# First attention of a two-block adaLN kernel: q's 72 operand rows from one broadcast transfer per half, k's from three transfers of 24 rows, out of two scratches in other orders

## The chip, the cores and the metric

One Trainium2 chip, all 8 cores. Each core works on one of the 8 sequences and exchanges nothing with the others. The metric is the device time in microseconds of the slowest core.

## The reference, cut to what matters

Each core takes one sequence of 512 tokens by 128 features through two adaLN blocks: attention with 16 heads of 8 features and a mixture of 8 experts; then a second attention with 4 heads of 128, and six layers of windowed attention with a gated feed-forward. The change lies in the first attention:

```python
q = _rope(proj(Wq, bq)); k = _rope(proj(Wk, bk)); v = proj(Wv, bv)   # (16 heads, 512 tokens, 8)
scores = jnp.einsum('bhtd,bhsd->bhts', q, k) / scale
attn = jax.nn.softmax(scores, axis=-1)
out = jnp.einsum('bhts,bhsd->bhtd', attn, v)
```

## The kernel before, in words

The stages stand one after the other: `prelude` (L193, the first norm and the weights' transposes), `attention0` (L328), `norms_and_mix` (L691), `experts_stage` (L751), the second attention, and the six layers (`la_` names), which take the larger part of the time. Between stages all engines meet.

`attention0` needs fp32 scores from bf16 matmuls. DVE's `split` (L597) cuts the rotated q and k (128 partitions = 16 heads x 8 features, by 512 tokens) each into three bf16 parts that sum to the fp32 value. A score is then a sum over 8 features and 3 x 3 pairs of parts, so over 72 rows: `KR = NP * NP * HD0 = 72`. The tile `qs` (printed as `a_stacked`) holds for each of the 16 heads 72 rows of q and 72 rows of k with 512 tokens; row p of q and row p of k must belong to the same feature, and all nine pairs of parts must occur. Three more rows (`KM = 75`) carry ones on k's side and the negated row maxima on q's side.

The rows are made through DRAM. `spill` (L380) writes the three parts to a scratch, one transfer of 128 KB for each part as soon as DVE has made it, and then waits until all three have landed (L384). `lay` (L386) reads them back into `qs`, in two halves of the heads: `HEADS[0]` is heads 0 to 3 (4 KB a row), `HEADS[1]` is heads 4 to 15 (12 KB a row). Before the change each half of q and each half of k takes three transfers of 24 rows. For q, transfer i lays part i three times (a broadcast over a leading dimension of 3, then 8 features); for k each transfer lays all parts by all features.

The order of the queues is written out by hand:

- SP (L413): the rows of ones; `spill` of q; `lay` of q's first half; a wait until k's first half has landed (L419); `lay` of q's second half; then, for each group of four heads, three small transfers of the maxima's rows (L424); then the weights of the next stage (`loads`).
- ACT (L572 to L574): `spill` of k; `lay` of k's first half; `lay` of k's second half; then its exponentials.
- PE: the projections, values and modulation (L432 to L300), then 64 steps of `largest` (L479; matmul L487), one per head and 128 queries. Steps 0 and 16 wait for both tensors' rows of that half (L483). DVE takes each step's row maximum (`maximum`, L625) out of three PSUM banks, and after every 16 steps splits the maxima (`split_maxima`, L628). From step 24 on PE also makes `scores` (L504), with the maxima's rows as part of the operands, ACT takes the exponentials (L558), and PE weighs the values (`weighted`, L520).

Of the kernel before, what the change touches and what calls it, by code (L numbers as in the profile page):

```python
# [8 lines left out]
BF16 = mybir.dt.bfloat16  # L9
# [7 lines left out]
B, T, D = 1, 512, 128  # L17
# [8 lines left out]
H0, HD0 = 16, 8  # L26
# [301 lines left out]
def attention0(core, loads, load_mask):  # L328
# [8 lines left out]
    nc, S = core.nc, core  # L337
# [3 lines left out]
    sm = {n: core.sem("a0_" + n) for n in names}  # L341
# [4 lines left out]
    GS = GH * TT  # L346
    NP = 3
    KR = NP * NP * HD0
# [6 lines left out]
    score_bank += [n % RING for n in range(LAG)]  # L355

    HEADS = [slice(0, GH), slice(GH, H0)]
    stacked = [[core.sem(f"a0_stacked_{'qk'[x]}{part}") for part in range(2)] for x in range(2)]
    with ExitStack() as ctx:
        ta, tb, qk, rest = (core.sb(ctx, "a0_" + n, [P, 2, T]) for n in ("ta", "tb", "qk", "rest"))  # L360
        pt = core.sb(ctx, "a0_pt", [P, NPT, T])
        scratch = nc.dram_tensor("a0_scratch", (2, NP, HD0, H0, T), BF16, kind="Internal").ap()
        parts = core.sb(ctx, "a0_parts", [P, 2, NP, T], BF16)
        ones = core.sb(ctx, "a0_ones", [NP, T], BF16)
        qs = core.sb(ctx, "a0_stacked", [P, 2, H0, T], BF16)
# [14 lines left out]
        def spill(eng, x, spilled):  # L380
            for i, step in enumerate((2, 4, 5)):
                eng.wait_ge(sm["parts_step"], 5 * x + step)
                eng.dma_start(scratch[x, i].rearrange("d h t -> h d t"), parts[:, x, i, :]).then_inc(sm[spilled], 16)
            eng.wait_ge(sm[spilled], 16 * NP)  # L384

        def lay(eng, x, part):  # L386

            heads = HEADS[part]  # L390
            for i in range(NP):
                to = qs[NP * HD0 * i:NP * HD0 * (i + 1), x, heads, :]
                rows = scratch[x].rearrange("i d h t -> i d (h t)")[:, :, T * heads.start:T * heads.stop]
                if x == 0:
                    rows = rows[i:i + 1].broadcast_to([NP] + list(rows.shape[1:]))
                to = to.rearrange("p h t -> p (h t)")
                eng.dma_start(to, rows).then_inc(stacked[x][part], 16)

        with nc.Block() as block:
            def head_of(n):  # L400
# [4 lines left out]
            @block.gpsimd  # L405
            def _(pool):
                pool.memset(vv[:, :, :, :].rearrange("p c h m -> p (c h m)"), 0.0).then_inc(sm["zeroed"], 1)
                pool.wait_ge(sm["zeroed"], 1)
                load_mask(pool)
                pool.memset(vv[:, :, :, HD0:HD0 + 1].rearrange("p c h m -> p c (h m)"), 1.0).then_inc(sm["zeroed"], 1)  # L410

            @block.sync
            def _(sp):  # L413
                sp.wait_ge(sm["ones_set"], 1)
                sp.dma_start(qs[KR:KM, 1, :, :], ones[:, :].unsqueeze(1).broadcast_to([NP, H0, T])).then_inc(sm["ones_ready"], 16)
                spill(sp, 0, "spilled_q")
                lay(sp, 0, 0)

                sp.wait_ge(stacked[1][0], 16 * NP)  # L419
                lay(sp, 0, 1)  # L420
                for g in range(NG):
                    sp.wait_ge(sm["rows_taken"], g + 1)
                    for i in range(NP):
                        sp.dma_start(qs[KR + i:KR + i + 1, 0, GH * g:GH * (g + 1), :],  # L424
                                     mb[GH * i:GH * (i + 1), g % 2, :]).then_inc(sm["rows_ready"], 16)

                loads(sp)

            @block.tensor
            def _(pe):  # L430
# [48 lines left out]
                def largest(n):  # L479
                    if n % NS in (0, GS):  # L480

                        for x in range(2):
                            pe.wait_ge(stacked[x][n // GS], NP * 16)  # L483
                    if n >= MAXB:

                        pe.wait_ge(sm["max_ready"], n - MAXB + 1)
                    pe.matmul(ring[:, n % MAXB, :], qs[0:KR, 0, n // TT, P * (n % TT):P * (n % TT) + P],  # L487
                              qs[0:KR, 1, n // TT, :], start=True, stop=True).then_inc(sm["score_done"], 1)
# [45 lines left out]
                for step in range(NS + LAG):  # L534
                    if step < NS:
                        largest(step)
                    n = step - LAG
                    if n >= 0:
                        scores(n)
                        if n % QB == QB - 1 and n > QB:  # L540
                            weighted(n // QB - 1)
                        if n % GS == 7 and n > GS:
                            turn_out(n // GS - 1)
                    if step >= GS and step % GS == 2 and step // GS <= NG:
                        turn_maxima(step // GS - 1)
# [6 lines left out]
            def _(act):  # L552
# [13 lines left out]
                def copy_out(g):  # L566
# [3 lines left out]
                    act.activation(os_[:, g % 2, :], og[:, g % 2, :], ACT.Identity).then_inc(sm["o_ready"], 1)  # L570

                spill(act, 1, "spilled_k")  # L572
                lay(act, 1, 0)
                lay(act, 1, 1)  # L574
                for step in range(GS, NS + LAG):
# [384 lines left out]
def ffn0(core, A, C, attention, layers):  # L960
# [5 lines left out]
    with ExitStack() as ctx:  # L966
# [25 lines left out]
        def load_small(pool):  # L992
# [4 lines left out]
            layers.load_mask(pool, C)  # L997

        attention0(core, loads, load_small)
        norms_and_mix(core, gb, gains, mix_w, mix_b, mix_loaded)  # L1000
        experts_stage(core, attention, later_loads, cast, rw, b1, b2, low, router_loaded, w1, w2)
# [1132 lines left out]
```

## Time and profile before

| | us |
|---|---|
| Three timed runs | 719.9, 725.69, 781.23; median 725.69 |
| The profiled execution's own time | 717.17 |
| Its span, slowest core (core 2) | 715.2 |
| Spans of the 8 cores | 708.3 to 715.2 |

The profile is of one execution of all cores; its rows are of core 2 unless another is named. Times are microseconds from the start of the core's span. PE is the matmul engine, PEld its weight loads, SPq and ACTq the queues of SP and ACT in which transfers are issued. "idle before" is the time in which an engine had nothing to do ahead of an instruction, with what ended it. In the tables by windows, PEclk is the granted TensorE clock as a share of full speed (0.50 is 1.2 GHz, 1.00 is 2.4 GHz), and the DMA share is the mean busy share of the core's 16 DMA engines.

### The profile page before, as it was taken

The numbers are of one execution on the slowest core, as the hardware profiler recorded it, in microseconds if no ns is written. First come the engines' busy times: TensorE is split into PE (matmuls) and PEld (weight loads), VectorE is DVE, ScalarE is ACT, GpSimd is POOL, SyncE is SP. The second block draws the span as 40 slices with busy tenths as digits, with TensorE's granted clock in tenths as the row PEclk, the third lists the DMA queues.
The fourth block names the chain that finished last, engine by engine and source line by source line (L and its number), as shares of the span: only waits on it lengthen the run. The fifth ranks groups of instructions, "written<-read, shape, count | busy, mean of one in ns | idle before, by whom it ended". The sixth has DMA issues, their size and how long they took to land.

```text
span 715.2 us, 14623 instructions; the slowest of 8 cores (708.3 to 715.2 us)
## 1 busy us (share of the span) xinstructions
PE 630.7 (88%) x5619; PEld 415.8 (58%) x5622; DVE 482.5 (67%) x841; ACT 464.8 (65%) x823; POOL 348.9 (49%) x233
## 2 busy tenths in 40 slices
PE   4458998699979756999999999999999999999984
PEld 3202222344439625777777777777777777777772
DVE  2656751431056587879797979797979797979733
ACT  3003666454452227888888888888888888888862
POOL 2200000002101259858685878587858785868630
PEclk8655899899999989999999999999999999999998
DMA  4440005374000000104010601070107010401010
GB/s 121 86 108 8 1 2 171 101 214 152 0 0 2 0 1 10 37 1 137 3 45 2 196 3 46 1 196 2 46 2 196 2 46 1 105 1 46 1 46 15
DMA packets 31301, 38.52 MB, mean 54 GB/s; under 512 B 12699, under 2 KB 23713, under 8 KB 30321
## 3 DMA queue, kind: packets, MB, share of 16 engines
q1 hardware_dynamic: 29577, 35.12, 17.6%
q10 hardware_dynamic: 792, 1.84, 1.1%
q0 software_dynamic: 864, 0.63, 0.7%
q8 instruction: 45, 0.74, 0.4%
q14 instruction: 23, 0.19, 0.1%
HBM read 27.35 MB, written 1.05 MB: 40 GB/s over the span
## 4 chain that ended last, share of the span: by engine, by line
PE 45%; ACT 8%; issue 7%; POOL 4%; DVE 1%; ACTq 0%; DVEq 0%; POOLq 0%
PE la_wide_banks L1525 11%; PE la_banks L1585 7%; PE la_banks L1556 7%; PE la_banks L1598 6%; PE la_banks L1564 6%; PE la_banks L1542 5%; ACT la_qb L1785 2%; ACT L1856 2%; ACT la_ff_gate L1864 1%; PE la_banks L1615 1%; PE la_banks L1609 1%; POOL la_qkn L1725 1%; ACT la_kt L1796 1%; POOL la_t L1715 1%; ACT la_pn L1811 1%
## 5 line engine op out<-in xcount | busy, mean ns | idle before, releaser
L1525 PE MATMUL la_wide_banks<-la_wqkv,xa 128*128 128x512 f32 x192 | 92.0, 603 | 7.7 <-POOL la_vn L1752 5.8
L1733 POOL TENSOR_TENSOR la_pr<-la_pr,la_max 128x512 f32<-128x512 f32 x48 | 61.0, 1270 | 74.3 <-DVE la_max L1933 74.3
L1715 POOL TENSOR_TENSOR la_t<-la_t 128x1024 f32<-128x1024 f32 x36 | 85.2, 2367 | 23.6 <-DVE la_t L1911 23.4
L1725 POOL TENSOR_TENSOR la_qkn<-la_t,la_rn 128x1024 f32<-128x1024 f32 x48 | 91.9, 1914 | 2.0
L1739 POOL TENSOR_TENSOR la_pn<-la_pn,la_rsum 128x768 f32<-128x768 f32 x48 | 70.6, 1472 | 18.0 <-DVE la_rsum L1940 16.5
L1830 ACT ACTIVATE la_pt<-la_banks 96x512 f32<-96x512 f32 (+1 forms) x96 | 53.1, 592 | 17.0 <-PE la_banks L1564 17.0
L1811 ACT ACTIVATE la_pn<-la_pr 64x512 f32<-64x512 f32 x96 | 60.2, 628 | 4.6 <-POOL la_pr L1733 3.5
L1906 DVE TENSOR_TENSOR la_t<-la_wide_banks,la_cs 128x1024 f32<-128x1024 f32 x48 | 58.1, 1210 | 5.4 <-ACT la_sq L1763 5.1
L1911 DVE TENSOR_TENSOR la_t<-la_wide_banks,la_cs 128x512 f32<-128x512 f32 x96 | 61.3, 680 | 0.0
L1938 DVE TENSOR_REDUCE la_sum<-la_pn 128x8 f32<-128x768 f32 x48 | 45.6, 950 | 22.4 <-ACT la_pn L1811 21.6
L1888 DVE TENSOR_REDUCE la_ss_floored<-la_sq 128x16 f32<-128x1024 f32 x48 | 58.3, 1214 | 0.7
L1556 PE MATMUL la_banks<-la_kt,la_qb 128*64 128x64 f32 x1536 | 52.5, 224 | 7.0 <-ACT la_kt L1796 6.2
L1556 PEld LDWEIGHTS la_banks<-la_kt,la_qb 128*64 128x64 f32 x1536 | 48.3, 138 | 17.0 <-ACT la_kt L1796 13.3
L1564 PE MATMUL la_banks<-square,la_pn 128*96 128x128 f32 (+1 forms) x384 | 55.2, 277 | 3.2 <-POOL la_pn L1739 2.3
L625 DVE TENSOR_REDUCE a_max<-a_ring 128x1 f32<-128x512 f32 x64 | 40.3, 684 | 26.1 <-PE a_ring L487 26.1
L1785 ACT ACTIVATE la_qb<-la_banks 64x512 f32<-64x512 f32 x96 | 56.6, 589 | 1.9 <-PE la_banks L1542 1.0
L877 POOL MEMSET rt_parts<- 128x384 f32 x1 | 0.4, 418 | 117.2 <-POOLq L702 117.2
L1564 PEld LDWEIGHTS la_banks<-square,la_pn 128*96 128x96 f32 (+1 forms) x384 | 43.1, 135 | 23.0 <-issue 17.7
L1763 ACT ACTIVATE la_sq<-la_wide_banks 128x1024 f32<-128x1024 f32 x48 | 49.2, 1024 | 9.5 <-PE la_wide_banks L1525 8.8
L1542 PE MATMUL la_banks<-square,la_qkn 128*128 128x128 f32 x384 | 51.3, 276 | 4.3 <-POOL la_qkn L1725 4.3
L1525 PEld LDWEIGHTS la_wide_banks<-la_wqkv,xa 128*128 128x128 f32 x192 | 33.4, 194 | 33.4 <-issue 24.4
L1542 PEld LDWEIGHTS la_banks<-square,la_qkn 128*128 128x128 f32 x384 | 42.9, 140 | 15.2 <-issue 7.5
(265 smaller groups left out, 1243.6 us busy)
## 6 DMA issues: line engine op xcount, KB each, us to landing
la_wqkv<-in_L_ffn_Wqkv SPq DMA_DIRECT2D x6, 1536.0 KB, 8.1
la_vp<-la_vn SPq DMA_DIRECT2D x24, 256.0 KB, 3.3
la_wo<-in_L_ffn_Wo SPq DMA_DIRECT2D x6, 512.0 KB
la_vp<-la_vn SPq DMA_DIRECT2D x24, 128.0 KB, 2.4
moe_w<-in_L_ffn_w SPq DMA_DIRECT2D x1, 2048.0 KB, 12.1
la_w<-in_L_ffn_W SPq DMA_DIRECT2D x6, 341.0 KB
a_stacked<-a_scratch ACTq DMA_DIRECT2D x3, 288.0 KB
a_stacked<-a_scratch SPq DMA_DIRECT2D x3, 288.0 KB
```

What stands on the lines that cost most here:

```text
L1525: mm = pe.matmul(to[:, half, :], x, me.wqkv[:, w, at:at + BANK], start=True, stop=True)
L1542: tr = pe.transpose(to[:, P * j:P * j + P], qkn[:, m, at:at + P], S.ident[:, :])
L1556: mm = pe.matmul(to[r:r + HALF, HALF * p:HALF * p + HALF], qb[:, n % 2, p, w, :], kt[:, p, at:at + 2 * WIN], start=True, stop=True, skip_g ...
L1564: tr = pe.transpose(to[0:keys, P * j:P * j + P], pn[:, (2 * n + u) % 4, NPAIR // 2 * v + j, 0:keys], S.ident[:, :])
L1715: pool.tensor_tensor(t1[:, m, :], t1[:, m, :], t2[:, m, :], ALU.add).then_inc(sem["rotated"], 1)
L1725: pool.tensor_tensor(qkn[:, m, :].rearrange("p (h d) -> p h d", h=H2), t1[:, m, :].rearrange("p (h d) -> p h d", h=H2), rn[:, m, :].unsque ...
L1733: pool.tensor_tensor(pr[:, u, :, :], pr[:, u, :, :], mx[:, i, :].unsqueeze(2).broadcast_to([P, NPAIR, 2 * WIN]), ALU.subtract).then_inc(se ...
L1739: pool.tensor_tensor(pn[:, i, :, keys], pn[:, i, :, keys], rs[:, i, :].unsqueeze(2).broadcast_to([P, NPAIR, 3 * WIN]), ALU.mult).then_inc( ...
L1785: ins = act.activation(qb[r, n % 2, 4 * g:4 * g + 4, :, WIN * half:WIN * half + WIN], mid[r, j, :].rearrange("p (a w t) -> p a w t", a=4, ...
L1811: ins = act.activation(pn[r, i, :, at:at + 2 * WIN], pr[r, u, :, :], ACT.Exp, scale=QK_SCALE)
L1888: dve.tensor_reduce(floored[:, m, :, 0], sq[:, m, :].rearrange("p (h d) -> p h d", h=H2), AX_X, ALU.add).then_inc(sem["raw_sums"], 1)
L1911: ins = dve.tensor_tensor(to2[:, :, to], raw[:, :, other], cs[:, w, 1, i, m, to].unsqueeze(1).broadcast_to([P, H2, hd]), ALU.mult)
```

## The change

q's scratch keeps its order in memory (part, feature, head, token), k's gets the order feature, part, head, token. For each half, q's 72 rows now come from one transfer: 24 source rows (part, feature), each read three times in succession (the broadcast is now the inner dimension of the source), so row p of q is part p/24, feature (p/3) mod 8. k's 72 rows still come from three transfers, each of all 24 source rows, now in the order feature, part. The waits on q's semaphores count one transfer instead of three (`LAYS`).

```diff
--- before.py
+++ after.py
@@ -355,11 +355,13 @@
     score_bank += [n % RING for n in range(LAG)]
 
     HEADS = [slice(0, GH), slice(GH, H0)]
+    LAYS = [1, NP]
     stacked = [[core.sem(f"a0_stacked_{'qk'[x]}{part}") for part in range(2)] for x in range(2)]
     with ExitStack() as ctx:
         ta, tb, qk, rest = (core.sb(ctx, "a0_" + n, [P, 2, T]) for n in ("ta", "tb", "qk", "rest"))
         pt = core.sb(ctx, "a0_pt", [P, NPT, T])
-        scratch = nc.dram_tensor("a0_scratch", (2, NP, HD0, H0, T), BF16, kind="Internal").ap()
+        scratch = [nc.dram_tensor("a0_scratch_q", (NP, HD0, H0, T), BF16, kind="Internal").ap().rearrange("i d h t -> d i h t"),
+                   nc.dram_tensor("a0_scratch_k", (HD0, NP, H0, T), BF16, kind="Internal").ap()]
         parts = core.sb(ctx, "a0_parts", [P, 2, NP, T], BF16)
         ones = core.sb(ctx, "a0_ones", [NP, T], BF16)
         qs = core.sb(ctx, "a0_stacked", [P, 2, H0, T], BF16)
@@ -380,7 +382,7 @@
         def spill(eng, x, spilled):
             for i, step in enumerate((2, 4, 5)):
                 eng.wait_ge(sm["parts_step"], 5 * x + step)
-                eng.dma_start(scratch[x, i].rearrange("d h t -> h d t"), parts[:, x, i, :]).then_inc(sm[spilled], 16)
+                eng.dma_start(scratch[x][:, i].rearrange("d h t -> h d t"), parts[:, x, i, :]).then_inc(sm[spilled], 16)
             eng.wait_ge(sm[spilled], 16 * NP)
 
         def lay(eng, x, part):
@@ -388,13 +390,15 @@
 
 
             heads = HEADS[part]
-            for i in range(NP):
-                to = qs[NP * HD0 * i:NP * HD0 * (i + 1), x, heads, :]
-                rows = scratch[x].rearrange("i d h t -> i d (h t)")[:, :, T * heads.start:T * heads.stop]
-                if x == 0:
-                    rows = rows[i:i + 1].broadcast_to([NP] + list(rows.shape[1:]))
-                to = to.rearrange("p h t -> p (h t)")
-                eng.dma_start(to, rows).then_inc(stacked[x][part], 16)
+            cols = slice(T * heads.start, T * heads.stop)
+            to = qs[0:KR, x, heads, :].rearrange("p h t -> p (h t)")
+            if x == 0:
+                rows = scratch[x].rearrange("d i h t -> (i d) (h t)")[:, cols]
+                eng.dma_start(to, rows.unsqueeze(1).broadcast_to([NP * HD0, NP, rows.shape[1]])).then_inc(stacked[x][part], 16)
+            else:
+                rows = scratch[x].rearrange("d i h t -> (d i) (h t)")[:, cols]
+                for i in range(NP):
+                    eng.dma_start(to[NP * HD0 * i:NP * HD0 * (i + 1), :], rows).then_inc(stacked[x][part], 16)
 
         with nc.Block() as block:
             def head_of(n):
@@ -416,7 +420,7 @@
                 spill(sp, 0, "spilled_q")
                 lay(sp, 0, 0)
 
-                sp.wait_ge(stacked[1][0], 16 * NP)
+                sp.wait_ge(stacked[1][0], 16 * LAYS[1])
                 lay(sp, 0, 1)
                 for g in range(NG):
                     sp.wait_ge(sm["rows_taken"], g + 1)
@@ -480,7 +484,7 @@
                     if n % NS in (0, GS):
 
                         for x in range(2):
-                            pe.wait_ge(stacked[x][n // GS], NP * 16)
+                            pe.wait_ge(stacked[x][n // GS], 16 * LAYS[x])
                     if n >= MAXB:
 
                         pe.wait_ge(sm["max_ready"], n - MAXB + 1)
```

## Rows read from the trace of the kernel before

**Rows 1.** All cores: span and mean granted clock

```profile
core 2: 715.2 us, clock 0.940
core 3: 714.6 us, clock 0.938
core 4: 708.3 us, clock 0.947
```

**Rows 2.** Waits between 20 and 60 us: who waited for whom, in total, times, longest

```profile
PE a_ring L487 <- DMA a_stacked<-a_scratch: 21.3, 2, 12.6
```

**Rows 3.** PE's timeline, 14 to 64 us: start, duration, work, idle before

```profile
38.41 9.15 PE L487 MATMUL a_ring<-a_stacked 72*128 72x512 bf16 x16 [12.57 <-DMA a_stacked<-a_scratch]
56.33 1.46 PE L487 MATMUL a_ring<-a_stacked 72*128 72x512 bf16 x3 [8.77 <-DMA a_stacked<-a_scratch]
...
62.52 0.59 PE L504 MATMUL a_ring<-a_stacked 75*128 75x512 bf16 x1 [0.86 <-DMA a_stacked<-a_parts]
```

**Rows 4.** DVE's timeline, 47 to 58 us

```profile
48.72 0.17 DVE L643 CAST a_low<-a_max 128x16 bf16<-128x16 f32 x1
...
49.77 0.17 DVE L648 TENSOR_TENSOR a_maxparts<-a_rem,a_maxparts 128x16 f32<-128x16 f32 x1
56.98 1.29 DVE L625 TENSOR_REDUCE a_max<-a_ring 128x1 f32<-128x512 f32 x2 [7.03 <-PE a_ring L487]
```

**Rows 5.** Timelines of the queues of ACT and SP: issues, their start and duration

```profile
26.54 2.44 ACTq L383 DMA_DIRECT2D a_scratch<-a_parts  x3
34.45 2.56 ACTq L397 DMA_DIRECT2D a_stacked<-a_scratch  x6
...
16.82 0.95 SPq L415 DMA_DIRECT2D a_stacked<-a_ones  x1
...
26.30 2.22 SPq L397 DMA_DIRECT2D a_stacked<-a_scratch  x3
...
38.29 2.11 SPq L397 DMA_DIRECT2D a_stacked<-a_scratch  x3
```

**Rows 6.** Line 383, the spills of q and k: from issue to landing

```profile
DMA to landing us min/median/max: 2.3/2.8/6.0
```

**Rows 7.** Windows of core 2: start:end length, busy times, PEclk, DMA share, GB/s

```profile
29.00:30.00 1.00, 0.00 (x0) 0.00 (x0) 0.90 (x11) 0.00 (x0) 0.00 (x0) 0.50 0.78 215
30.00:31.00 1.00, 0.00 (x0) 0.00 (x0) 0.83 (x6) 0.00 (x0) 0.00 (x0) 0.50 0.43 123
31.00:34.00 3.00, 0.00 (x0) 0.00 (x0) 1.03 (x5) 0.00 (x0) 0.00 (x0) 0.50 0.19 72
34.00:35.00 1.00, 0.00 (x0) 0.00 (x0) 0.00 (x0) 0.00 (x0) 0.00 (x0) 0.50 0.01 4
36.00:37.00 1.00, 0.00 (x0) 0.00 (x0) 0.00 (x0) 0.00 (x0) 0.00 (x0) 0.50 0.81 246
36.90:44.40 7.50, 5.99 (x11) 1.12 (x11) 5.37 (x9) 0.00 (x0) 0.00 (x0) 0.50 0.64 126
50.00:55.00 5.00, 0.00 (x0) 0.00 (x0) 0.00 (x0) 0.00 (x0) 0.00 (x0) 0.50 0.19 79
```

**Rows 8.** Windows of core 0, same columns, over the same two stretches of its own

```profile
34.00:40.00 6.00, 4.85 (x9) 0.92 (x9) 4.23 (x8) 0.00 (x0) 0.00 (x0) 0.50 0.68 152
40.00:51.00 11.00, 4.30 (x8) 0.73 (x7) 6.47 (x16) 0.00 (x0) 0.00 (x0) 0.50 0.19 78
```

**Rows 9.** Windows of core 2 behind the second wait: granted clock 0.50, then 1.00

```profile
62.52:69.01 6.49, 6.49 (x16) 1.84 (x16) 4.74 (x8) 4.19 (x7) 0.00 (x0) 0.50 0.01 3
69.00:76.76 7.76, 7.76 (x29) 1.94 (x28) 4.19 (x11) 3.33 (x6) 0.00 (x0) 0.50 0.00 1
76.76:84.00 7.24, 7.17 (x40) 1.96 (x37) 5.36 (x9) 4.51 (x9) 0.00 (x0) 1.00 0.01 2
```

**Rows 10.** PE's timeline, 56 to 122 us: the same steps at either clock

```profile
62.90 0.63 PE L487 MATMUL a_ring<-a_stacked 72*128 72x512 bf16 x1
...
63.75 0.63 PE L487 MATMUL a_ring<-a_stacked 72*128 72x512 bf16 x1
...
69.01 1.94 PE L520 MATMUL a_og<-a_pt,a_v 128*32 128x512 f32 x8
70.88 0.61 PE L487 MATMUL a_ring<-a_stacked 72*128 72x512 bf16 x1
...
80.07 0.39 PE L487 MATMUL a_ring<-a_stacked 72*128 72x512 bf16 x1
...
83.18 0.39 PE L487 MATMUL a_ring<-a_stacked 72*128 72x512 bf16 x1
```

## The prediction, made before the changed kernel was seen

> **What bounds the kernel now.** First the cores: spans of 708.3 to 715.2 us, the slowest core 2 [rows 1]. Next the waits of the stage that the change touches: PE waits twice for q's and k's rows, 21.3 us in total [rows 2]. PE's timeline shows both: step 0 of `largest` starts at 38.41 after 12.57 us idle, and step 16 at 56.33 after 8.77 us idle [rows 3]. In neither stretch has another engine work for the chain: DVE is done with the first maxima at 49.94 (49.77 + 0.17) and then idles 7.03 us [rows 4]. What comes behind hangs on these steps alone: the weights of the next stage are issued by SP behind the last maxima's rows, and all engines meet at the stages' ends. So a microsecond off either wait is a microsecond off the end, as long as nothing else is late there.
>
> What ends the waits is seen in the queues and in the DMA share. SP issues q's first half from 26.30 and q's second from 38.29 (after k's first half has landed); ACT issues k's spills from 26.54 and all of k's lays from 34.45 [rows 5]. The table of windows tells how many DMA engines work [rows 7]:
>
> - 31 to 34: share 0.19, 72 GB/s. That is 3 of 16 engines (3/16 = 0.1875), some 24 to 26 GB/s each. q's first half is in flight.
> - 50 to 55: share 0.19 again, 79 GB/s: q's second half alone, until about 55.8. 864 KiB (885 kB) / 79 = 11.2 us.
> - 36 to 37: share 0.81, 246 GB/s: k's lays, which have no leading dimension of 3.
>
> So each of q's old transfers works on three engines, as many as its leading broadcast has copies. k's use most of them.
>
> **The change part by part.** *q's lays go from 3 engines to more.* The new source has 24 rows outermost, the destination 72; k's lays, 24 against 24, run at a share near 0.8 [rows 7], and I take q's for the same, about 12 engines. The Trainium skill, DMA: Bandwidth & Descriptors, section "Why a DMA increments its semaphore by 16 and not by 1", says that the engine count is the largest number up to 16 that divides the outermost sizes of both sides. By that rule it was 3 and becomes 12; the 0.19 agrees, the 12 for q no row shows yet.
>
> *A: k's spills are set free.* The spills take 2.3 us at best and 2.8 in the median from issue to landing, the slowest 6.0 [rows 6]. It is the last of k's: issued as the third of 26.54 + 2.44, so about 28.4, + 6.0 is 34.4, where ACT goes on [rows 5]. In this time the share is 0.78, then 0.43, then 0.19 [rows 7]: most engines are done with the spill by 31, and the three that q's first half occupies hold its last share. On 12 engines q's 288 KiB (295 kB) cost each engine 295 / (12 x 26.3) = 0.9 us instead of 3.7. So the last spill lands 2.3 to 3.2 us after its issue plus up to 0.9: 6.0 - (3.2 + 0.9) = 1.9 us earlier at least, 6.0 - 2.3 = 3.7 at most. I take 2.5, near the median spill with the 0.9 added. ACT's lays of k, PE's step 0 (38.41 - 34.45 = 3.96 behind the first issue) and SP's issue of q's second half all move with it. q's first half, landed by 34 before and about 31 after, is late at neither end; DVE's own work ahead of the maxima ends near 32, still before the new 35.9. At PE's step 0, k's first half stays the last to come.
>
> *B: q's second half.* In the times of before (A is taken off on both sides): k's second half runs 36.9 to 44.4, where the core moves 126 GB/s although many engines are at work, and core 0 moves 152 [rows 7, 8]. Something other than the number of engines limits these reads; no row shows what. The changed q reads the same kind of rows behind or beside them. Its cost therefore has two ends:
>
> - as slow as core 2's k: 885 / 126 = 7.0 us behind 44.4, so 51.4, + 0.5 until PE starts (55.8 to 56.33 before), 51.9. Gain 56.33 - 51.9 = 4.4 us.
> - four times the 79 GB/s of three engines: 2.8 us, so 47.2, + 0.5. Then the rows are no longer last: DVE is busy to 49.94, and the gain is all of its 7.03 us idle and no more.
>
> I take core 0's 152 GB/s, since nothing holds that core's k back and both cores must meet the same limit: 5.8 us, 50.2, + 0.5 = 50.7, gain 5.6 us. DVE's splitting of the maxima (48.72 to 49.94) lay under the wait; what is left of the wait covers it still, and in the fast case it is what is late next.
>
> *Issue times.* SP issued three transfers of 24 rows in 2.22 and 2.11 us; one of 48 rows took 0.95 [rows 5]. One of 72 rows should take 0.7 (as one of 24) to 1.3 us. So SP is 0.8 to 1.5 us sooner through, and behind it nothing waits until the maxima's rows: no cost, and no gain of its own, since q's data queues behind k's. k's own lays keep their count, row size and row distance in memory (16 KB); its spill writes 1 KB pieces as before. Price 0, between -0.3 and +0.3 by the nearest rows, k's lays and spills themselves. Matmuls, maxima and exponentials keep their shapes: 0.
>
> **The sum.** 2.5 + 5.6 = 8.1 us, between 1.9 + 4.4 = 6.3 and 3.7 + 7.0 = 10.7. The profiled execution took 717.17 us (span 715.2 and 2.0 around it), which gives 709.1. The timed runs before lie higher, 719.9 at the lowest and 725.69 in the median, so the same change gives 711.8 and 717.6 there. What comes on top of a run only lengthens it, so I carry the sum to the lowest timed run: 711.8, and say 711.5.
>
> The other cores have the same two waits (core 0 idles at 40 to 51 with the same 0.19 [rows 8]), and core 3 is within 0.6 us of core 2 [rows 1]. It gets A and its own B, so that the slowest core does not take the gain back.
>
> **The rivals.**
>
> 1. *The clock rises sooner.* From 56.33 to 76.76 PE runs at 0.50 of its clock, then at 1.00 [rows 9]. At 0.50, steps of `largest` with `scores` come every 0.85 us (62.90, 63.75) and the eight matmuls of `weighted` take 1.87 (69.01 to 70.88), so four steps with their four cost 4 x 0.85 + 1.87 = 5.3 us; at 1.00 four steps take 83.18 - 80.07 = 3.1 [rows 10]. If the vanished 8.8 us of idling lets the clock rise by the time of step 24, the 14.2 us from 62.52 to 76.76 shrink by 2.2/5.3, 5.9 us: 8.1 + 5.9 = 14.0, 705.9 by the lowest timed run. Against it: the sixteen steps of 38.41 to 47.56 and even 6.49 us of PE wholly busy (62.52 to 69.01) left the clock at 0.50 [rows 3, 9]. The Trainium skill, TensorE: Matmul & The Clock Gate, section "Part 1: The HAM clock gate", has the clock held back until PE has been busy a while and lowered again by idling; by that the shorter idle should help, and the row of 6.49 us speaks against it.
>
> 2. *q stays on three engines.* If the broadcast is still what is spread, 72 rows go as 3. Then both waits stay, and the time is that of before, 717 to 720. For it: every transfer of q in this trace has 0.19. Against it: k's lays, whose source has 24 rows outermost.
>
> 3. *Slower: q and k hinder each other's reads.* k's reads get 126 to 152 GB/s on many engines, a lone q 79 on three [rows 7, 8]. Now each source row is also read three times running by one engine, on the engines that k uses. If the two together fall under a total rate R, step 16 comes later than before. With A gained, both seconds (1770 kB from 36.9) must take until 55.8 + 2.5 = 58.3 before the kernel loses: R = 1770 / 21.4 = 83 GB/s is where it turns. At 60 GB/s they take 29.5 us, 8.1 past the turn: 728. Against it: no row with more than three engines is as low as 83.
>
> The Trainium skill's same page, section "Rules for kernel authors", says that transfers of several queues share the same 16 engines and interleave, so spreading them wins no bandwidth. By that rule alone A would be nought and the sum 5.6; the 0.19 from 31 to 34 says that 13 engines stood idle, so here there is bandwidth to win.
>
> **How the numbers follow.** The forecast, both waits cut by 6.3 to 10.7 us: 0.76; its own range is 709 to 714. The clock rises sooner: 0.12. q stays on three engines: 0.08. Slower: 0.04. A gain over 2% (14.4 us) lies in the first rival and at the rim of the two upper ends together: 0.10. Slower by over 2%: 0.03. Within 2%, which is about what a measurement of this kernel can tell from no change: 0.87. The range takes in the profiled execution's lower level with the upper ends (717.2 - 10.7 = 706.5) and part of the first rival, 704, and upward the median's level (725.7 - 8.1 = 717.6) and the second rival, 719.
>
> **What would show it.** In the changed profile the 0.19 is gone; the slowest of k's spills lands in about 3.5 us instead of 6.0 and ACT's lays start near 32; PE's step 0 starts near 36 and step 16 near 48 with a wait of 2 to 4 us, DVE's idle time there about 1.5. A wrong engine count shows as 0.19 behind k's lays. A wrong rate shows in q's second half alone: if it lands with k's, B was too small; if the wait before step 16 is still over 5 us, B was too large. The clock's rise should come 20 us behind step 16, as now; sooner means the first rival.

## The result, and the profile after

The changed kernel takes 715.6 us in the median of four runs (709.91 to 717.93), against 725.73 in the median of four of the kernel before (719.9 at the lowest). The ratio is 0.989, with an interval of 0.9841 to 0.994: about 8 us faster, within the 2% band. Medians are 10.1 us apart, the lowest runs 10.0. The forecast was 711.5, range 704 to 719. The profiled execution took 715.32 us, only 1.9 less than that of before; where its gain went is told below. For two of the experiments, e5 and e6, too few executions came in that were not slowed by a lowered clock to give a ratio, and the profiled one of e6 was itself slowed, so that its span is left out.

First the cores, as before. The slowest is now core 1; core 2, which set the end before [rows 1], has lost 12.1 us of its span:

```profile
core 1: 712.6 us, clock 0.937
core 2: 703.1 us, clock 0.953
core 3: 709.4 us, clock 0.939
```

The rest of this section stays on core 2, the core of the rows of before. Its waits between 20 and 60 us, where PE spent 21.3 us before [rows 2]:

```profile
PE a_ring L491 <- DMA a_stacked<-a_scratch_k: 11.1, 1, 11.1
PE a_ring L491 <- DMA a_stacked<-a_scratch_q: 0.7, 1, 0.7
```

The first wait is shorter, the second as good as gone. PE's timeline, 30 to 60 us, against [rows 3]: step 0 at 35.03 instead of 38.41, step 16 at 44.83 instead of 56.33, the first step of `scores` at 51.45 instead of 62.52. Step 16 follows 0.65 us behind step 15, which ends at 44.18:

```profile
35.03 9.15 PE L491 MATMUL a_ring<-a_stacked 72*128 72x512 bf16 x16 [11.06 <-DMA a_stacked<-a_scratch_k]
44.83 1.46 PE L491 MATMUL a_ring<-a_stacked 72*128 72x512 bf16 x3 [0.65 <-DMA a_stacked<-a_scratch_q]
...
51.45 0.58 PE L508 MATMUL a_ring<-a_stacked 75*128 75x512 bf16 x1 [0.64 <-DMA a_stacked<-a_parts]
```

DVE's timeline, 44 to 48 us. Before, 7.03 us lay between these two [rows 4]; now there is nothing between the splitting of the maxima and the maximum of step 16, not even a bracket with idle time:

```profile
46.39 0.17 DVE L652 TENSOR_TENSOR a_maxparts<-a_rem,a_maxparts 128x16 f32<-128x16 f32 x1
46.48 1.88 DVE L629 TENSOR_REDUCE a_max<-a_ring 128x1 f32<-128x512 f32 x3
```

The queues of SP and ACT, against [rows 5]. SP issues q's halves as one transfer each (the 10.00 us include SP's wait between them). ACT lays k 30.45 - 25.71 = 4.74 us behind q's first issue; before it was 34.45 - 26.30 = 8.15:

```profile
25.71 10.00 SPq L397 DMA_DIRECT2D a_stacked<-a_scratch_q  x2
...
25.75 2.44 ACTq L385 DMA_DIRECT2D a_scratch_k<-a_parts  x3
30.45 2.57 ACTq L401 DMA_DIRECT2D a_stacked<-a_scratch_k  x6
```

The lines of q's lays (their issue: min, median, max in ns) and of the spills, whose slowest landed after 6.0 us before [rows 6]:

```profile
L397 SPq DMA_DIRECT2D a_stacked<-a_scratch_q x2: 806/820/835, 25.7 to 34.9; - x2
```

```profile
DMA to landing us min/median/max: 2.3/2.7/3.0
```

Last the windows, with the columns of [rows 7]:

```profile
28.00:29.00 1.00, 0.00 (x0) 0.00 (x0) 0.93 (x10) 0.00 (x0) 0.00 (x0) 0.50 0.77 262
29.00:30.00 1.00, 0.00 (x0) 0.00 (x0) 0.83 (x6) 0.00 (x0) 0.00 (x0) 0.50 0.60 183
30.00:31.40 1.40, 0.00 (x0) 0.00 (x0) 1.22 (x6) 0.00 (x0) 0.00 (x0) 0.50 0.02 7
33.40:38.50 5.10, 3.47 (x7) 0.70 (x7) 2.85 (x5) 0.00 (x0) 0.00 (x0) 0.50 0.76 178
38.50:44.10 5.60, 5.60 (x10) 0.94 (x9) 5.60 (x11) 0.00 (x0) 0.00 (x0) 0.50 0.65 162
39.70:44.10 4.40, 4.40 (x8) 0.73 (x7) 4.40 (x9) 0.00 (x0) 0.00 (x0) 0.50 0.60 151
51.45:59.80 8.35, 8.35 (x23) 2.02 (x23) 6.38 (x14) 4.78 (x8) 0.00 (x0) 0.50 0.01 2
59.80:76.90 17.10, 15.29 (x86) 4.82 (x83) 13.42 (x27) 10.70 (x20) 0.00 (x0) 1.00 0.00 1
```

The 0.19 is gone. The spills and q's first half are done by 30; k's lays run from 31.4, q's second half from 38.5, still beside k's, and from 39.7 to 44.1 alone, at a share of 0.60 and 151 GB/s. Clock and steps behind it are looked at further down.

### The profile page after: what moved, and what is told of

It reads as the page before. It is cut to its first block, busy times and chain, and to the rows that moved or that the text cites. A ratio compares the mean times of both kernels' runs of the same rounds, so it can differ in the third digit from the quotient of the medians.

```text
span 712.6 us, 14622 instructions; the slowest of 8 cores (703.1 to 712.6 us)
## 1 busy us (share of the span) xinstructions
PE 640.3 (90%) x5622; PEld 422.0 (59%) x5622; DVE 483.0 (68%) x841; ACT 464.9 (65%) x823; POOL 348.7 (49%) x233
## 4 chain that ended last, share of the span: by engine, by line
PE 47%; ACT 9%; issue 7%; DVE 2%; POOL 1%; ACTq 0%; DVEq 0%; POOLq 0%
PE la_wide_banks L1529 11%; PE la_banks L1560 7%; PE la_banks L1589 7%; PE la_banks L1602 6%; PE la_banks L1568 6%; PE la_banks L1546 5%; ACT la_qb L1789 2%; ACT L1860 2%; ACT la_ff_gate L1868 1%; ACT la_kt L1800 1%; PE la_banks L1619 1%; PE la_banks L1613 1%; ACT la_pn L1815 1%; PE la_wide_banks L1537 0%; POOL la_qb L1754 0%
## 5 line engine op out<-in xcount | busy, mean ns | idle before, releaser
L1815 ACT ACTIVATE la_pn<-la_pr 64x512 f32<-64x512 f32 x96 | 60.2, 627 | 4.8 <-POOL la_pr L1737 3.6
L1560 PE MATMUL la_banks<-la_kt,la_qb 128*64 128x64 f32 x1536 | 54.1, 228 | 7.0 <-ACT la_kt L1800 6.2
L1560 PEld LDWEIGHTS la_banks<-la_kt,la_qb 128*64 128x64 f32 x1536 | 49.9, 141 | 17.0 <-ACT la_kt L1800 13.3
```

Source lines behind the costliest of these rows:

```text
L1560: mm = pe.matmul(to[r:r + HALF, HALF * p:HALF * p + HALF], qb[:, n % 2, p, w, :], kt[:, p, at:at + 2 * WIN], start=True, stop=True, skip_g ...
L1815: ins = act.activation(pn[r, i, :, at:at + 2 * WIN], pr[r, u, :, :], ACT.Exp, scale=QK_SCALE)
```

## The experiments

One core is a narrow base: the front part of a run varies by a microsecond or two between executions. So each run is read in this table too, though each row is still one execution. Its columns are medians over the eight cores, in us, from the timelines: **lay** from SP's first lay of q to ACT's first lay of k; **step 0** from SP's first lay of q to PE's step 0; **idle** DVE's idle time before the maximum of step 16 (a hair below nought where they overlap in the trace); **rise** from the first step of `scores` to the rise of the granted clock from 0.50 to 1.00; the span; and the ratio of times with its interval.

```
run                     lay   step 0  idle   rise   span    ratio
before                  7.9   11.8    5.6    14.1   712.2   1
after                   4.9    9.1    0.0     9.5   706.0   0.989   0.9841-0.9940
e1_after_again          4.9    9.4   -0.1    11.6   705.4   0.9863  0.9820-0.9905
e2_k_scratch_old        5.0   10.2    2.1    11.3   708.3   0.9923  0.9896-0.9949
e3_first_half_only      5.0   10.3    6.4    10.0   712.2   1.0003  0.9974-1.0031
e4_second_half_only     8.0   11.6    2.5    13.7   709.6   0.9979  0.9942-1.0016
e5_q_three_strided      5.3    9.9   -0.1    11.7   705.6   -
e6_padded_rows          4.7    8.9    0.1    14.3   -       -
e7_q_no_wait           10.8   14.8   -0.1    14.0   709.3   0.9971  0.9940-1.0002
e8_q_after_k_spill      5.4   15.9   -0.1    12.0   711.5   0.9944  0.9920-0.9968
e9_narrow_second        4.8    8.9    6.9     9.8   710.6   0.9963  0.9929-0.9998
e10_narrow_first        5.8   11.6    0.0    14.4   706.8   0.9924  0.9891-0.9956
e11_table_24x3          5.1    9.1    0.0    10.0   704.0   -
e12_table_72            5.1   10.7    0.2    12.0   708.3   -
```

e11 and e12 were executed once each. They, e5 and e6 are judged by their traces. How far a row can move by itself is seen in e12: its front is that of the changed kernel, but step 0 comes at 10.7 instead of 9.1. So a difference of 1.6 us or less in the column step 0 shows nothing by itself. Among the rows with the changed kernel's transfers of k and twelve engines for q's second half, **idle** stays between -0.1 and 0.2.

### The first four: the change again, and its parts

**e1** is the changed kernel unchanged, beside the others.

> The changed kernel once more, beside the kernel before on this chip. Theory (q's lays moved from three DMA engines to twelve; both waits of PE shrink): ratio 0.985 to 0.992; from SP's first lay of q to PE's step 0 about 9.1 us in the median of the cores (11.8 before), DVE idle ahead of step 16 under 2 us (5.6 before). Rival (the gain of the first comparison came from luck with the clock's phase): ratio 0.995 to 1.0.

The ratio is 0.9863, and the table repeats both effects (9.4 and -0.1). The gain is real, and its size is the same within the two intervals.

**e2** gives k's scratch its old order and reads it as 8 features by 3 parts.

```diff
-nc.dram_tensor("a0_scratch_k", (HD0, NP, H0, T), ...)
+nc.dram_tensor("a0_scratch_k", (NP, HD0, H0, T), ...).rearrange("i d h t -> d i h t")
...
-rows = scratch[x].rearrange("d i h t -> (d i) (h t)")[:, cols]
+rows = scratch[x].rearrange("d i h t -> d i (h t)")[:, :, cols]
```

> As the changed kernel, but k's scratch keeps the old order (part, feature) and is read with 8 features outermost, so k's lays work on 8 engines if the outermost size counts. Theory (engines that q's transfers get are the whole gain): time within 0.3% of the changed kernel, k's first half lands up to 0.5 us later. Rival (k's new scratch order matters): 2 us or more of the gain is lost, ratio to before 0.992 to 0.995.

```profile
33.12 4.71 ACTq L401 DMA_DIRECT2D a_stacked<-a_scratch_k  x6
...
50.78 1.46 PE L491 MATMUL a_ring<-a_stacked 72*128 72x512 bf16 x3 [3.51 <-DMA a_stacked<-a_scratch_q]
```

The order of k's scratch matters, which the prediction had at nought. In the packets' records at most 12 rows of k are in flight at a time on nearly all cores, before and after the change, 3 of q's before and 12 after, and 8 of k's here (overlaps of under 0.04 us, where one row hands over to the next, left out). So the six transfers of k fell from 12 engines to 8; they also took 4.71 us to issue instead of 2.57. Of DVE's idle time 2.1 us come back. Step 0 is 1 us later, which by itself is no more than e12's row moves. The ratio is 0.9923, where the change has 0.989 and 0.9863; the intervals overlap, so the size of the cost is not settled by the times. The Trainium skill, DMA: Bandwidth & Descriptors, section "Why a DMA increments its semaphore by 16 and not by 1", takes the largest number up to 16 that divides the outermost sizes of both sides: 3 for q before, 12 for 24 against 72, 8 for 8 against 24. The traces agree with all three: 3, 12 and 8 rows at a time.

**e3** and **e4** were to apply the change to one half alone. To keep q and k in step, the other half keeps the old rows, and k's scratch the old order.

```diff
 # e3; e4 has "part != 1" and, below, "== 1"
+if part != 0:
+    (the three transfers of before, for q and for k)
+    return
...
-pe.wait_ge(stacked[x][n // GS], 16 * LAYS[x])
+pe.wait_ge(stacked[x][n // GS], 16 * (LAYS[x] if n // GS == 0 else NP))
```

> Only the first half (heads 0 to 3) is laid in the new way, from k's scratch in the old order; the second half as before. Theory: term A alone. From SP's first lay of q to PE's step 0 about 9.1 us instead of 11.8, DVE idle ahead of step 16 stays at 5.6 us or more, gain 2 to 3 us, ratio 0.996. Rival (only the number of SP's issues counts, one for three): step 0 comes at most 1 us earlier.

> Only the second half (heads 4 to 15) is laid in the new way; the first half as before. Theory: term B alone. Step 0 stays 11.8 us behind SP's first lay of q, DVE's idle ahead of step 16 falls from 5.6 to under 2 us, gain 5 to 6 us, ratio 0.992. Rival (q's and k's second halves share one limit of reading, so that engines do not count): DVE's idle stays over 4 us.

Both missed: 1.0003 and 0.9979. PE's second wait on core 2, in e3 and then in e4:

```profile
53.11 1.46 PE L499 MATMUL a_ring<-a_stacked 72*128 72x512 bf16 x3 [7.59 <-DMA a_stacked<-a_scratch_q]
```

```profile
51.75 1.46 PE L499 MATMUL a_ring<-a_stacked 72*128 72x512 bf16 x3 [4.22 <-DMA a_stacked<-a_scratch_q]
```

They carry e2's penalty: whichever half is new reads k with 8 rows outermost. In e3 step 0 then comes 10.3 behind SP's first lay, 1 us later than after the change; in e4 k's second half, which q's must follow, is the slower one, and 2.5 us of idle time stay. So these two don't separate the parts; e9 and e10 do it again without that fault. One thing they do show: with q's first half on three engines as of old (e4), the lay of k waits 8.0 us and step 0 is at 11.6, as before. Against e2, which has q's first half on twelve engines and the same spills, that is the link of A itself: the lay of k at 8.0 instead of 5.0. The landing of the spills on core 2, in e4 and then in e2:

```profile
DMA to landing us min/median/max: 2.3/2.8/6.1
```

```profile
DMA to landing us min/median/max: 2.3/2.6/3.5
```

### The next four: how q is issued, and when

**e5** lays q by three transfers of 24 rows each, into every third partition, without a broadcast.

```diff
-eng.dma_start(to, rows.unsqueeze(1).broadcast_to([NP * HD0, NP, rows.shape[1]])).then_inc(...)
+for i in range(NP):
+    eng.dma_start(to[i:KR:NP, :], rows).then_inc(stacked[x][part], 16)
```

> As the changed kernel, but q comes in three transfers of 24 rows per half without a broadcast: transfer i writes every third partition. Twelve engines each, the same source rows and the same row order, three issues for one. Theory (engines count, not the number of transfers): within 0.3% of the changed kernel, DVE's idle ahead of step 16 under 2 us. Rival (one transfer instead of three is what helps, by issue time): step 0 and step 16 each 1 to 1.5 us later than in the changed kernel.

Both waits are cut as in the change: idle -0.1, span 705.6 in the median of cores. Step 0 is 9.9 behind SP's first lay instead of 9.1 to 9.4. So neither the one transfer nor the broadcast inside it makes the gain. What e5 shares with the change is the twelve engines, the order of the rows and k's scratch; e9 and e10 tell these apart. Its second half moves no faster:

```profile
41.50:46.00 4.50, 4.40 (x8) 0.73 (x7) 4.50 (x9) 0.00 (x0) 0.00 (x0) 0.50 0.62 158
```

**e6** pads both scratches by one head, so that a row is no longer 16 KB from the next.

```diff
-(NP, HD0, H0, T)   and   (HD0, NP, H0, T)
+(NP, HD0, H0 + 1, T)   and   (HD0, NP, H0 + 1, T)
```

> As the changed kernel, but the rows of both scratches lie 17 KB apart instead of 16. It tests what holds k's and q's second halves at 0.8 to 1.0 us per 12 KB row on twelve engines where three engines need 0.46. Theory (the power-of-two distance makes the engines meet in the same place of the memory): 0.46 to 0.6 us per row, over 250 GB/s, k's and q's second halves both through before step 16. Rival (a limit on the side of the target or of all cores' reading): 0.8 to 1.0 us as before. The kernel's time is the same in either case within 0.3%, as the wait before step 16 is nearly gone; step 0 may gain 0.5 us.

```profile
38.50:43.10 4.60, 3.26 (x6) 0.52 (x5) 4.57 (x9) 0.00 (x0) 0.00 (x0) 0.50 0.59 142
```

142 GB/s with q's second half alone, no more than the 151 above, and 0.84 us for a 12 KB row of q in the median of the packets' records, as in the changed kernel: the row distance is not the limit.

**e7** takes away SP's wait for k's first half, so that q's second half is issued right behind the first.

```diff
-sp.wait_ge(stacked[1][0], 16 * LAYS[1])
 lay(sp, 0, 1)
```

> As the changed kernel, but SP issues q's second half at once, without the wait for k's first half. Theory: q's 885 kB fall on the same twelve engines as k's last spill, which lands 2 to 5 us later, so step 0 comes 2 to 5 us later and the wait before step 16 is gone: 2 to 4 us slower than the changed kernel. Rival (the transfer fits into the idle time of the DMA engines between k's spill and k's lays): step 0 within 1 us of the changed kernel, 0 to 1 us faster.

ACT's lays and PE's step 0 on core 2, and then the landing of the spills:

```profile
36.40 2.57 ACTq L401 DMA_DIRECT2D a_stacked<-a_scratch_k  x6
...
42.03 10.95 PE L490 MATMUL a_ring<-a_stacked 72*128 72x512 bf16 x19 [18.50 <-DMA a_stacked<-a_scratch_k]
```

```profile
DMA to landing us min/median/max: 2.3/3.2/9.3
```

The spill of k now waits behind 864 KiB of q: its slowest part lands after 9.3 us instead of 3.0, and step 0 comes 14.8 behind SP's first lay, 5.6 later than after the change (I had expected 2 to 5). It is A turned round, and larger.

**e8** lets SP wait for k's spills only, not for k's first half.

```diff
-sp.wait_ge(stacked[1][0], 16 * LAYS[1])
+sp.wait_ge(sm["spilled_k"], 16 * NP)
```

> As the changed kernel, but SP waits for k's spills only and issues q's second half beside k's first half. Theory: the engines take turns between the two queues, k's first half (295 kB) lands 1 to 3 us later and step 0 with it, DVE's idle before step 16 is 0: 1 to 2 us slower than the changed kernel. Rival (k's rows keep ahead, as they are issued first): same step 0, 0 to 1 us faster.

```profile
34.16 3.87 ACTq L401 DMA_DIRECT2D a_stacked<-a_scratch_k  x6
44.70 10.95 PE L491 MATMUL a_ring<-a_stacked 72*128 72x512 bf16 x19 [18.06 <-DMA a_stacked<-a_scratch_k]
```

I had expected a small cost. It is 15.9 - 9.1 = 6.8 us at step 0, of which 10.5 - 4.1 = 6.4 lie between ACT's first lay and step 0: q's large rows are issued together with k's first, smaller ones, and these share the engines with them: a 4 KB row of k takes 0.26 us in the median of the packets' records, after the change 0.16. The second wait is gone in both runs and the steps run through (x19 instead of x16 and x3), so that e8 is still faster than before; for e7 the interval just reaches 1.

### The last four: the parts apart, and the limit of the rate

**e9** and **e10** keep the changed kernel's orders of rows and scratches. q's second half (e9) or first half (e10) goes by eight transfers of 3 source rows, so on three engines.

```diff
 # e9; e10 has "part == 0" and, below, "!= 0"
+n = NP if part == 1 else NP * HD0
+for r in range(0, NP * HD0, n):
+    eng.dma_start(to[NP * r:NP * (r + n), :], rows[r:r + n].unsqueeze(1).broadcast_to([n, NP, ...])).then_inc(...)
...
+pe.wait_ge(stacked[x][n // GS], 16 * (LAYS[x] if x or n // GS != 1 else HD0))
```

> As the changed kernel (k's scratch and lays too), but q's second half comes in eight transfers of 9 rows, three source rows outermost, so on three engines again. Term A alone, without the change of k's engines that e3 brought. Theory (engines of q's second half are term B): step 0 stays 9.1 us behind SP's first lay of q, DVE's idle ahead of step 16 is 5 to 6.5 us instead of 0, about 5.6 us slower than the changed kernel, ratio to before 0.996. Rival (the new row order and k's scratch bring the gain): idle under 2 us.

> As the changed kernel, but q's first half comes in eight transfers of 9 rows on three engines. Term B alone. Theory (q's first half on three engines holds k's last spill): ACT's lays of k start 7.5 to 8 us behind SP's first lay of q instead of 4.9, step 0 11.5 to 12 us instead of 9.1, DVE's idle ahead of step 16 near 0; ratio 0.992. Rival (the spill is late for another cause): 4.9 and 9.1 stay.

In e9, on core 2, the window of q's second half, then PE's and DVE's second wait in the timeline, then the landing of the spills:

```profile
39.00:49.00 10.00, 2.57 (x5) 0.42 (x4) 4.75 (x13) 0.00 (x0) 0.00 (x0) 0.50 0.19 79
```

```profile
50.50 1.46 PE L493 MATMUL a_ring<-a_stacked 72*128 72x512 bf16 x3 [8.92 <-DMA a_stacked<-a_scratch_q]
...
51.14 1.89 DVE L631 TENSOR_REDUCE a_max<-a_ring 128x1 f32<-128x512 f32 x3 [7.19 <-PE a_ring L493]
```

```profile
DMA to landing us min/median/max: 2.4/3.3/4.0
```

The 0.19 and the 79 GB/s are back for the second half alone, to the digit of [rows 7], and with them the idle time; step 0 keeps its gain (8.9). The idle time is 6.9 us, 1.3 more than before, as eight transfers take longer than three did; by that much e9 makes the kernel slower than A alone would. In e10, on core 2:

```profile
38.04 9.15 PE L493 MATMUL a_ring<-a_stacked 72*128 72x512 bf16 x16 [14.66 <-DMA a_stacked<-a_scratch_k]
49.19 1.46 PE L493 MATMUL a_ring<-a_stacked 72*128 72x512 bf16 x3 [1.99 <-DMA a_stacked<-a_scratch_q]
```

```profile
DMA to landing us min/median/max: 2.3/2.9/4.6
```

Here step 0 falls back to 11.6 and the idle time stays away. But step 0 is late by another path than the one I had expected. The lay of k was to start 7.5 to 8 us behind SP's first lay and starts after 5.8, as the slowest spill lands after 4.6 us on core 2, and on the other cores after 3.4 to 5.0. What is late is behind it: q's first half comes in eight issues of 0.68 us, spread over 5.8 us where three took 2.22, so it is still in flight beside k's first half, and from ACT's first lay to step 0 it takes 6.0 us instead of 4.1. So e10 puts step 0 where it was before, but it doesn't show A's link; e4 does, with the old transfers: 8.0, 6.1 and 11.6.

The timed ratios follow: A alone (e9) 0.9963, a gain of 0.37% or 2.7 us; B alone (e10) 0.9924, 0.76% or 5.5 us. Their sum is 8.2 us, that is 0.9887, next to the 0.989 and 0.9863 of the whole change. The intervals of the two are some 2.4 us to either side, so that each part has a share is shown, and how large it is only roughly.

**e11** and **e12** read q's second half from a constant table in device memory: 24 rows, each three times (e11), or 72 rows, each once (e12). The scores of the heads of that half are thus computed from other numbers; the work stays the same.

```diff
+if part == 1:
+    eng.dma_start(to.bitcast(F32), S.source[0:24, :].unsqueeze(1).broadcast_to([24, NP, 3072])).then_inc(...)   # e11
+    eng.dma_start(to.bitcast(F32), S.source[0:72, :]).then_inc(...)   # e12
+    return
```

> As the changed kernel, but q's second half is read from 24 rows of 12 KB of an input table instead of the scratch, each three times, so the scores of heads 4 to 15 are of other numbers. It asks what holds these reads at 0.8 us per row. Theory (the scratch's place in memory is slow): 0.46 to 0.55 us per row, over 250 GB/s once k is through. Rival 1 (reading each row three times running) and rival 2 (the side of the target: 72 partitions by twelve engines): 0.75 to 0.9 us as in the changed kernel.

> As e11, but from 72 different rows of the table, nothing read twice; the scores of heads 4 to 15 are of other numbers again. If repetition is what slows e11, this one has 0.46 to 0.55 us per row; if it is the side of the target, or what all eight cores read at once, both have 0.75 to 0.9 us.

The windows with q's second half alone, e11 and then e12:

```profile
39.70:44.50 4.80, 2.58 (x5) 0.42 (x4) 4.59 (x13) 0.00 (x0) 0.00 (x0) 0.50 0.54 125
```

```profile
40.70:45.30 4.60, 3.91 (x7) 0.62 (x6) 4.60 (x9) 0.00 (x0) 0.00 (x0) 0.50 0.65 158
```

125 and 158 GB/s, and in both 0.84 us for a 12 KB row in the median of the eight cores. Neither the scratch's place in memory nor the reading of each row three times sets the limit.

## Why the prediction was right, and the step that was not

**What bounds the kernel.** Right. Two waits of PE were cut, and the time fell with them.

**The engines.** Right: 12 for q, as for k, by the rows in flight at a time. The rival in which q stays on three is out; e9 brings it back for the second half, with its 0.19, and e4 for the first.

**A, 2.5 us (1.9 to 3.7).** Measured 11.8 - 9.1 = 2.6 in the medians of the cores; on core 2 (38.41 - 26.30) - (35.03 - 25.71) = 2.8. Its working holds: the slowest spill lands after 3.0 us instead of 6.0 (I had said about 3.5), and ACT's lays come 3.0 us sooner behind SP's first lay. The 3.2 us in the lower bound stands in none of the rows; it is the landing of k's first spill in the trace of before. Of the gain at the lays, 0.2 to 0.6 us are given back, since k's rows then take longer to step 0 (4.58 instead of 3.96 on core 2). e4 against e2 shows the link: with q's first half on three engines the lay of k waits 8.0 us, on twelve 5.0. e9 has A alone. The rule weighed against A, that queues share the same engines so that spreading wins nothing (the Trainium skill, DMA: Bandwidth & Descriptors, section "Rules for kernel authors"), did not decide here: its sum of 5.6 would have left step 0 at 11.8 behind the first lay, and it is at 9.1. That rule is about issuing from several queues, and the change issues from the same two. What was won is the release of three engines that another queue's spill needed.

**B, 5.6 us (4.4 to 7.0).** The sum is right and one step of it is not. Median of the cores: DVE's idle time 5.6 before, 0.0 after. On core 2 it is the 7.0 of the upper end. The step that failed is "q's data queues behind k's", with 152 GB/s only from k's last byte on, which was to leave a wait of 2 to 4 us before step 16 and 1.5 us of DVE's idle time. Measured on core 2: from step 0 to q's last row it took 44.1 - 35.0 = 9.1 us; by my working it was 50.2 - 38.4 = 11.8. k's second half was done 1.4 us sooner (the window of 0.60 begins at 39.7, 4.6 behind step 0, before it was 6.0), and q had 885 - 151 x 4.4 = 221 kB over by then, another 1.4 us at 162 GB/s. So q does not queue behind k, it starts beside k's tail; by the packets' records it did so before too, with its first row at 42.5 and k's last byte at 44.4. The wait is 0.65 us, and DVE's splitting of the maxima covers it. On six of the eight cores 0.3 us or less is left; core 3 idles longest, 1.85 us. That the median still gives 5.6 is luck of a kind: the other cores idled only 5.1 to 5.7 us before, save core 7, so B was bounded by what there was to win. The 152 GB/s itself holds on core 2, with 151; by the packets' records cores 0 and 3 had some 125 and 122.

Why k's second half ran slower on core 2 before (126 GB/s) is not settled.

**Rival 3, q and k hinder each other.** Not to the point where the kernel loses. By the packets' records the 1770 kB of both second halves take 10.7 us on core 2, 166 GB/s, and 14.2 us on core 3, the slowest, 125 GB/s; it would turn at 83. Both are in flight for only 1.1 us on core 2. On core 3 they are for 2.9 us, and there the rate does fall to 85 GB/s, from 117 with k alone:

```profile
36.00:38.00 2.00, 2.00 (x5) 0.33 (x4) 2.00 (x5) 0.00 (x0) 0.00 (x0) 0.50 0.73 117
38.30:41.20 2.90, 2.90 (x6) 0.52 (x5) 2.90 (x6) 0.00 (x0) 0.00 (x0) 0.50 0.65 85
```

Why core 3 is slow already with k alone is open. And the mechanism exists elsewhere: in e7 and e8, where q's large rows come ahead of k's spill or beside k's first half, step 0 loses 5.6 and 6.8 us. SP's wait for k's first half keeps it away.

**Rival 1, the clock rises sooner.** It was to rise 20 us behind step 16. On core 2 it rose 59.8 - 44.8 = 15.0 us behind it, and the rise after the first step of `scores` came at 9.5 us in the median instead of 14.1. That looks like the rival, but the experiments don't bear it out: e9 has the whole idle time back, 6.9 us, and rises at 9.8; e7 and e10 have none, and rise at 14.0 and 14.4. The rise varies between cores and executions and these runs tie it to no idle time ahead of it. What sets it is open. How much of the time hangs on it can be bounded. The end of attention comes 60.2 us behind the first step of `scores` instead of 61.8, in the median of cores of one execution each. But the spans follow the place of that first step and not the rise (medians, against before, in us): after the change it comes 7.4 sooner and the span is 6.2 shorter, in e1 7.2 and 6.8, in e9, with the early rise, 1.6 and 1.6, in e10, with the late one, 5.8 and 5.4. In no run of the table that has a span are the two further apart than 1.5, and an early rise does not make the span the shorter one. So the gain is that of the waits, and by these rows the clock changes it by no more than 1.5 us.

**Price of k's new scratch, 0.** Right for the change as made, but for a reason that I did not give. New rows for q need k's in the order feature, part. With the new scratch these are 24 rows in one run and go on 12 engines as before; with the old scratch they are 8 by 3, and e2 shows the cost: 2.1 us of DVE's idle time, and 0.3 to 0.6% of the time (2.4 to 4.3 us) by the two ratios of the change, with intervals that overlap.

**Issue times.** 0.82 us for one transfer of 72 rows, inside 0.7 to 1.3. e5 issues three and gains the same.

**Profiled executions only 1.9 us apart.** The slowest cores are 2 before and 1 after. Core 1's own stretches, with its granted clock:

```profile
53.42:69.20 15.78, 15.78 (x46) 4.19 (x47) 9.49 (x19) 7.62 (x14) 0.00 (x0) 0.50 0.01 2
...
113.60:120.40 6.80, 5.26 (x10) 2.70 (x10) 0.75 (x1) 1.41 (x4) 0.00 (x0) 0.50 1.03 294
127.30:130.70 3.40, 3.15 (x8) 1.87 (x8) 1.25 (x3) 0.77 (x2) 0.00 (x0) 0.50 0.00 0
134.10:140.90 6.80, 6.80 (x15) 3.70 (x16) 4.53 (x19) 2.89 (x4) 0.07 (x1) 0.50 0.77 170
```

Its first step of `scores` is at 53.42, 9.1 us ahead of core 2's before. Then it loses against core 2 of before: attention ends 63.5 us behind that step instead of 61.9 (1.6), the experts another 81.4 us later instead of 78.7 (2.7), the rest takes 514.3 instead of 512.1 (2.2). 9.1 - 6.5 = 2.6, the difference of the spans, 715.2 - 712.6 (712.6 + 2.7 around it is 715.3). Most of it lies in stages that the change doesn't touch. In the median of the cores too this execution loses there, 80.9 us in the experts instead of 78.7 and 514.3 in the rest instead of 512.2, but e1, the same kernel, has 79.4 and 512.7. What makes it so is open. The median span fell from 712.2 to 706.0, by 6.2, and the lowest timed runs by 10.0. One profiled execution is not the measure here.

**The level.** To carry the sum to the lowest timed run gave 711.5, between the lowest after (709.91) and the median (715.6). Carried to the median it would have given 717.6. Both are within 4.1 us.

## What to carry to other kernels

Where several transfers run at once, look at the DMA share before anything else: here a share of 3/16 showed that a transfer was on three engines, and the outermost sizes of its two sides said why. Put a large common factor outermost, on both partners that must keep the same order of rows. What it costs is not only its own duration: the spill of another queue may be waiting for the share that lies on those few engines. And once transfers are wide, their order counts more than their rate: a large one that started early pushed a small one that was needed first back by some 6 us (e7, e8).

## What the runs showed that was not expected

- **Twelve engines here gave each less than three.** Three engines moved 79 GB/s, 26 each; twelve moved 151 to 162, some 13 each, and a row of 12 KB took 0.84 us instead of 0.46 in the median of the packets' records. Not the row distance (e6), not the scratch's place or repeated reading (e11, e12), not the broadcast (e5). The core's DMA can do more, with 16 engines and rows of the same 12 KB into 128 partitions: the kernel before, while the layers' weights arrive, in a window of core 2:

```profile
406.00:409.00 3.00, 3.00 (x40) 1.88 (x36) 2.82 (x6) 2.38 (x8) 2.92 (x2) 1.00 1.00 385
```

  That is 24 GB/s for each of the 16, and by the packets' records such a row takes 0.46 to 0.49 us there on every core. So the number of engines by itself does not slow them either. The eight cores load there at different times, between 397 and 412 us of their spans. Whether the 72 target partitions or all eight cores reading at the same time sets the lower rate was not tried.
- **The order of rows also prices the issue.** Six transfers of k took 2.57 us to issue as 24 rows and 4.71 as 8 by 3 (e2); e4 has three of each in one execution, at 1.32 and 2.17 us. The order is not all of it: in e8, beside q's rows, the 24-row form took 3.87.
- **e8 and e7 cost alike at step 0.** Holding q back until k is spilled, but not until k's first half is laid, lost more (6.8 us at step 0) than not holding it back at all (5.6). The difference is within what a row of the table moves by itself, and the timed ratios, 0.9944 and 0.9971, lie the other way with overlapping intervals.
